# A sparse-input network kernel: the first tiles come as one slab on ScalarE's queue, with its opening, its seam and its end ordered anew

## The chip, the core and the metric

The kernel runs on one core of a Trainium2 chip. The core has five engines with queues of their own: TensorE (PE, whose weight loads are shown as PEld), VectorE (DVE), ScalarE (ACT), GpSimd (POOL) and SyncE (SP, which here only issues transfers). The metric is the device time of one execution in microseconds; lower is better. A profile is one execution with the hardware profiler on; its span runs from the first to the last instruction, and its own time is a little longer than the span.

## The reference

```python
wp = wfts @ ft_w.T + ft_b          # wfts, bfts: 1024 x 5120, nearly all zeros; ft_w: 257 x 5120
bp = bfts @ ft_w.T + ft_b
w, wpsqt = wp[:, :256], wp[:, 256:]
b, bpsqt = bp[:, :256], bp[:, 256:]
acc = stm * concat([w, b], 1) + (1 - stm) * concat([b, w], 1)
x = crelu(acc)                     # crelu: clip to 0..1
x = crelu(x @ l1_w.T + l1_b)       # 512 -> 32
x = crelu(x @ l2_w.T + l2_b)       # 32 -> 32
x = x @ l3_w.T + l3_b              # 32 -> 1
return x + (wpsqt + bpsqt) * (stm - 0.5)
```

All of it is float32. The large work is the product of 2048 rows (white and black) with 256 of the 257 columns of `ft_w`; column 257 (`psqt`) is a weighted sum over the features of each row.

## The kernel before, in words

**Tiles.** The 1024 samples are done in two phases of 512. A phase has 20 slots, so there are 40 in all, numbered s = 0 to 39. A slot is two tiles of 128 features by 1024 columns (512 samples, white and black), 1 MB in all, in `x_raw`, a ring of six slots. The weights come in chunks of four feature tiles (512 KB, `w_raw`, a ring of two) and only in phase 0: they stay in SBUF as two parts, `w_hi` (rounded, by ScalarE) and `w_lo` (what rounding left, by VectorE), so that two fast products give the float32 result.

**One slot.** TensorE does 16 products of 512 columns (2 tiles, 2 halves of the outputs, 2 blocks, high and low part; line 617). Its input `x_cast` is a rounded copy of `x_raw`, in a ring of four: VectorE makes the even slots' copies (line 480), ScalarE the odd ones' (line 427), and the copy of slot s waits until slot s-4 is through. For psqt VectorE adds each tile, times its weights, into `psq_acc` (two instructions per slot, line 492); three pairs of slots (4 and 5, 6 and 7, 12 and 13) leave this to TensorE instead (`psq_products`, line 631). ScalarE checks for each pair of slots that the input's low 16 bits are zero (`check_low_bits`, line 420). A place in the ring of six is loaded anew only after its copy, its check and its psqt sum are done (`load_slot`).

**The opening.** SyncE begins with half of weight chunk 0, then tile 1, the chunk's other half, tile 2 and so on; ScalarE's queue loads tile 0 (line 429). The first four slots come as single tiles and are copied tile by tile (`cast_first`, line 502). Eight products of a constant (line 670, `WARM`) run before data is there. VectorE sets up psqt's weights after all eight tiles' copies, and adds the psqt of slots 0 to 3 only in the turns of slots 4 to 7.

**The seam.** Phase 0's results are taken up while TensorE is in phase 1: VectorE sums psqt before slot 20, mixes white and black in two runs of five instructions in the turns of slots 23 and 24 (lines 247 to 259), and TensorE does the layers ahead of slots 25, 27 and 29 (`PE_LAYERS`). The biases come in as products of one row (lines 300, 307, 321). From slot 26 (`PSQ_FIRST`) VectorE does a slot's psqt before its copy.

**The flag.** Ahead of slot 36 (`PE_FLAG`) TensorE adds up the checks (line 699), and all engines read the result: were a low bit set, a general path would run. With these inputs it does not. The sum waits for all 20 checks, and VectorE issues it only behind its last psqt sum.

**The end.** The last three slots are done output block by output block, each taken up by ScalarE and VectorE as it is done, and then the layers of phase 1 follow, and a copy and a store by ScalarE.

The order on each engine is written out by hand; the tables at the head of the kernel (`FIRST`, `ACT_CAST`, `PE_PAIRS`, `PE_LAYERS` and the others) set it.

## Time and profile before

| | |
|---|---|
| median of 3 runs | 181.5 us (179.94, 181.5, 181.71) |
| the profiled execution's own time | 179.63 us |
| its span | 177.8 us |
| mean granted TensorE clock | 0.988 |
| PE, DVE, ACT busy | 165.0, 142.0, 120.9 us |
| moved | 48.18 MB, mean 271 GB/s |
| a load of one slot | 1024 KB; a tile or a weight chunk 512 KB; constants 309.5 KB |

Busy time is the time in which an engine had an instruction in work. TensorE's products overlap in the pipe, so a product's listed duration is longer than the distance to the next; the pace is read from the distances between starts. Where rows of several engines stand together, the idle time in square brackets names what the engine waited for.

### The profile page before, as it was taken

The numbers are of one execution on the slowest core, as the hardware profiler recorded it, in microseconds if no ns is written. First come the engines' busy times: TensorE is split into PE (matmuls) and PEld (weight loads), VectorE is DVE, ScalarE is ACT, GpSimd is POOL, SyncE is SP. The second block draws the span as 40 slices with busy tenths as digits, with TensorE's granted clock in tenths as the row PEclk, the third lists the DMA queues.
The fourth block names the chain that finished last, engine by engine and source line by source line (L and its number), as shares of the span: only waits on it lengthen the run. The fifth ranks groups of instructions, "written<-read, shape, count | busy, mean of one in ns | idle before, by whom it ended". The sixth has DMA issues, their size and how long they took to land.

```text
span 177.8 us, 2100 instructions
## 1 busy us (share of the span) xinstructions
PE 165.0 (93%) x798; PEld 127.7 (72%) x798; DVE 142.0 (80%) x156; ACT 120.9 (68%) x79; POOL 2.1 (1%) x9
## 2 busy tenths in 40 slices
PE   7599999999999999999999997779999999599992
PEld 2388877676788868887788865558788886487870
DVE  0455897979792999999999999999999988154671
ACT  2355698959599799999999663907596979801110
POOL 4000000000000000000000000000000000000000
PEclk9999999999999999999999999999999999789999
DMA  4999979699999999999995629997294800000000
GB/s 125 394 413 411 427 265 418 216 405 372 423 431 419 411 416 370 431 415 411 420 391 238 236 31 405 337 335 308 50 416 147 338 0 0 2 0 4 4 0 0
DMA packets 8235, 48.18 MB, mean 271 GB/s; under 512 B 920, under 2 KB 928, under 8 KB 3616
## 3 DMA queue, kind: packets, MB, share of 16 engines
q1 hardware_dynamic: 8064, 47.51, 67.5%
q10 hardware_dynamic: 160, 0.53, 1.0%
q8 instruction: 7, 0.11, 0.3%
q14 instruction: 4, 0.03, 0.0%
HBM read 48.03 MB, written 0.00 MB: 270 GB/s over the span
## 4 chain that ended last, share of the span: by engine, by line
PE 27%; DVE 13%; issue 10%; ACT 3%; DVEq 0%; ACTq 0%
PE bank L617 24%; DVE psq_acc L492 5%; ACT low_bits L420 3%; DVE x_cast L480 3%; PE bank L314 1%; DVE diff L251 1%; DVE hidden L253 1%; DVE diff L247 1%; DVE hidden L255 1%; DVE psq_acc L269 1%; PE bank L327 0%; PE bank L334 0%; DVE psq_acc L273 0%; DVE psq_acc L490 0%; DVE hidden L281 0%
## 5 line engine op out<-in xcount | busy, mean ns | idle before, releaser
L617 PE MATMUL bank<-x_cast,w_hi 128*128 128x512 f32 x320 | 103.3, 401 | 3.6 <-DVE x_cast L502 1.9
L617 PE MATMUL bank<-x_cast,w_lo 128*128 128x512 f32 x320 | 101.3, 394 | 0.0
L492 DVE SCALAR_TENSOR_TENSOR psq_acc<-x_raw,con,psq_acc 128x1024 f32<-128x1024 f32 x64 | 78.0, 1277 | 0.0
L617 PEld LDWEIGHTS bank<-x_cast,w_hi 128*128 128x128 f32 x320 | 60.0, 191 | 20.9 <-issue 4.6
L420 ACT ACTIVATE low_bits<-x_raw 128x4096 uint8<-128x4096 uint16 x20 | 72.4, 3621 | 0.4 <-DMA x_raw<-x 0.3
L617 PEld LDWEIGHTS bank<-x_cast,w_lo 128*128 128x128 f32 x320 | 61.2, 191 | 13.2
L427 ACT CAST x_cast<-x_raw 128x2048 fp32r<-128x2048 f32 x18 | 34.5, 1915 | 24.1 <-PE bank L617 17.9
L480 DVE CAST x_cast<-x_raw 128x2048 fp32r<-128x2048 f32 x18 | 22.0, 1222 | 5.2 <-DMA x_raw<-x 3.5
L472 DVE TENSOR_TENSOR w_lo<-w_raw,w_hi 128x1024 fp32r<-128x1024 f32 x9 | 11.0, 1222 | 4.7 <-ACT w_hi L411 4.7
L502 DVE CAST x_cast<-x_raw 128x1024 fp32r<-128x1024 f32 (+1 forms) x9 | 5.6, 633 | 10.3 <-DMA x_raw<-x 10.2
L411 ACT CAST w_hi<-w_raw 128x1024 fp32r<-128x1024 f32 x9 | 9.4, 1048 | 5.3 <-DMA w_raw<-w 5.3
L236 ACT ACTIVATE black<-bank,con 128x256 f32<-128x256 f32 (+1 forms) x6 | 3.3, 550 | 14.0 <-PE bank L617 14.0
L247 DVE SCALAR_TENSOR_TENSOR diff<-bank,con,black 128x256 f32<-128x256 f32 (+1 forms) x6 | 3.4, 571 | 6.1 <-ACT black L236 6.1
L670 PE MATMUL bank<-diff 128*128 128x512 bf16 x8 | 3.6, 631 | 1.3 <-POOL diff L400 1.3
L432 ACT CAST w_hi<-w_raw 128x256 fp32r<-128x256 f32 (+1 forms) x3 | 1.3, 476 | 5.0 <-DMA w_raw<-w 5.0
L420 ACT ACTIVATION_READ_ACCUMULATOR low_bits<-x_raw 128x1 f32 x20 | 3.9, 195 | 0.0
L289 ACT COPY y<-bank 128x128 f32<-128x128 f32 x2 | 0.5, 257 | 4.8 <-PE bank L334 4.8
L269 DVE TENSOR_TENSOR psq_acc<-psq_acc 128x1024 f32<-128x1024 f32 x2 | 2.5, 1226 | 1.7 <-issue 1.6
L255 DVE SCALAR_TENSOR_TENSOR hidden<-bank,con,diff 128x256 f32<-128x256 f32 (+1 forms) x6 | 3.4, 566 | 0.0
L259 DVE TENSOR_SCALAR hidden<-hidden 128x512 f32<-128x512 f32 (+1 forms) x6 | 3.1, 516 | 0.2
L251 DVE TENSOR_TENSOR diff<-diff,side 128x256 f32<-128x256 f32 (+1 forms) x6 | 3.1, 514 | 0.2
L253 DVE TENSOR_TENSOR hidden<-black,diff 128x256 f32<-128x256 f32 (+1 forms) x6 | 3.1, 514 | 0.2
(44 smaller groups left out, 32.4 us busy)
## 6 DMA issues: line engine op xcount, KB each, us to landing
x_raw<-x SPq DMA_DIRECT2D x36, 1024.0 KB, 6.8
w_raw<-w SPq DMA_DIRECT2D x9, 512.0 KB, 10.3
x_raw<-x SPq DMA_DIRECT2D x7, 512.0 KB, 9.2
x_raw<-x ACTq DMA_DIRECT2D x1, 512.0 KB, 5.4
w_raw<-w SPq DMA_DIRECT2D x2, 256.0 KB, 5.7
side<-stm SPq DMA_DIRECT2D x1, 512.0 KB, 7.4
con<-consts SPq DMA_DIRECT2D x1, 309.5 KB, 9.9
out<-y ACTq DMA_DIRECT2D x2, 2.0 KB
```

The source lines that it names most:

```text
L247: nc.vector.scalar_tensor_tensor(by_block(diff[:, n0:n1]), white, bias, by_block(black[:, m, n0:n1]), ALU.add, ALU.subtract).then_inc(mix_ ...
L251: nc.vector.tensor_tensor(diff[:, n0:n1], diff[:, n0:n1], sides, ALU.mult).then_inc(mix_step[run], 1)
L253: nc.vector.tensor_tensor(hidden0[:, m, n0:n1], black[:, m, n0:n1], diff[:, n0:n1], ALU.add).then_inc(mix_step[run], 1)
L255: nc.vector.scalar_tensor_tensor(by_block(hidden0[:, MT + m, n0:n1]), white, bias, by_block(diff[:, n0:n1]), ALU.add, ALU.subtract).then_i ...
L411: nc.scalar.copy(w_hi[:, c * KC:(c + 1) * KC, :], w_raw[:, c % W_RING]).then_inc(hi_ready, 1)
L420: nc.scalar.activation(low_bits[:, :, :], words.rearrange("p k (n h) -> p k n h", h=2)[:, :, :, 0], ACT.Copy, accum_out=low_sums[:, pair:p ...
L427: nc.scalar.copy(x_cast[:, s % CASTS], x_raw[:, s % RING]).then_inc(act_cast_ready, 1)
L472: nc.vector.tensor_tensor(w_lo[:, c * KC:(c + 1) * KC, :], w_raw[:, c % W_RING], w_hi[:, c * KC:(c + 1) * KC, :].bitcast(F32), ALU.subtrac ...
L480: nc.vector.tensor_copy(x_cast[:, s % CASTS], x_raw[:, s % RING]).then_inc(dve_cast_ready, 1)
L492: done = nc.vector.scalar_tensor_tensor(acc, x_raw[:, s % RING, kk], weight, acc, ALU.mult, ALU.add)
L502: nc.vector.tensor_copy(x_cast[:, t // KS, t % KS, cols], x_raw[:, t // KS, t % KS, cols]).then_inc(cast_first_ready, 1)
L617: return nc.tensor.matmul(bank[:, acc_bank(s // PER, m, b), :], (w_hi, w_lo)[part][:, k, m * P:(m + 1) * P], x_cast[:, s % CASTS, kk, b * ...
```

## The change

It has these parts; those about where bytes lie serve the first.

1. `w_raw` and `x_raw` become one tensor, with the weight chunk's tiles stored in reverse, so that weight tiles 0 and 1 and sample tile 0 are neighbours. The host sends these three as one array, `slab` (768 KB), loaded by one transfer on ScalarE's queue. SyncE's queue begins with tile 1.
2. `WARM` goes from 8 to 15.
3. Slot 4 is loaded and copied tile by tile too (`FIRST = 5`). Weight chunk 2 is loaded before it, as it was.
4. TensorE takes psqt of slots 0 to 3 (in two groups ahead of slot 4) in place of slots 4 to 7. VectorE takes each other slot's psqt in that slot's own turn. The set-up of psqt's weights moves ahead of the copy of tile 7.
5. ScalarE also makes slot 24's copy. In phase 1 it checks a pair of slots before it copies the pair's second slot.
6. VectorE copies before it adds psqt, up to slot 37. The layers of phase 0 stand ahead of slots 25, 29 and 33, and their output after slot 37.
7. In phase 0's layers the biases are added by VectorE (one instruction more for each of the two hidden layers) and by ScalarE's output copy; three products of one row go. In phase 1's they stay as products, both issued first, and the output has four rows: psqt goes there by four products one after the other, and the last layer is one product.

```diff
-WARM = 8
-FIRST = 4
+WARM = 15
+FIRST = 5
+FIRST_TILES = (slice(KC - 1, KC), slice(KC - KS, KC - 1), slice(0, KC - KS))
-ACT_CAST = {s for s in range(FIRST, SLOTS) if s % 2 == 1}
-PE_PAIRS = {7: (4,), 9: (6,), 15: (12,)}
+ACT_CAST = {s for s in range(FIRST, SLOTS) if s % 2 == 1} | {24}
+PE_PAIRS = {4: (0, 2), 15: (12,)}
-DVE_HIDDEN = (29, 31)
-PSQ_FIRST = 26
-PE_LAYERS = (25, 27, 29)
-ACT_OUTPUT = 33
+DVE_HIDDEN = (29, 33)
+PSQ_FIRST = 38
+PE_LAYERS = (25, 29, 33)
+ACT_OUTPUT = 37
...
+        def load_slab(eng):
+            eng.dma_start(raw[:, W_END - KS * HALF:W_END + WIDE], slab).then_inc(slab_landed, 16)
...
-            sp.dma_start(w_raw[:, 0, 0:KS], w[0][:, 0:KS]).then_inc(w_first_landed[0], 16)
             load_first(1)
-            sp.dma_start(w_raw[:, 0, KS:KC], w[0][:, KS:KC]).then_inc(w_first_landed[1], 16)
+            sp.dma_start(w_raw[:, w_place(0), 0:KC - KS], w[0][:, 0:KC - KS]).then_inc(w_first_landed, 16)
...
             load_first(7)
+            load_weights(2)
+            load_first(8)
+            load_first(9)
...
-            act.dma_start(x_raw[:, 0, 0], x[0][:, 0]).then_inc(x_first_landed[0], 16)
-            for part, tiles in enumerate((slice(0, 1), slice(1, KS), slice(KS, KC))):
-                act.wait_ge(w_first_landed[tiles.start // KS], 16)
+            load_slab(act)
+            act.wait_ge(slab_landed, 16)
+            for part, tiles in enumerate(FIRST_TILES):
+                if part == 2:
+                    act.wait_ge(w_first_landed, 16)
...
-                if s % 2 == 1 and s == SLOTS - 1:
+                if s % 2 == 1 and s > PER:
                     check_low_bits(s // 2)
                 if s in ACT_CAST:
                     cast_slot(s)
...
             for t in range(KS, FIRST * KS):
-                if t == 2 * KS:
-                    lo_part(1)
-                dve.wait_ge(x_first_landed[t], 16)
+                if t == 2 * KS or t == 4 * KS:
+                    lo_part(t // KC)
+                wait_tile(dve, t)
                 cast_first(t, slice(0, WIDE))
+                if t == 3 * KS:
+                    set_up_psq()
+            wait_landed(dve, FIRST - 1)
+            add_psq(FIRST - 1)
...
-                if s < 2 * FIRST:
-                    wait_landed(dve, s - FIRST)
-                    add_psq(s - FIRST)
-                elif s not in PE_PSQ:
+                if s not in PE_PSQ:
                     wait_landed(dve, s)
                     add_psq(s)
...
                     pe_psq(pe, 0)
-                    pe_l1_bias(pe)
                     for m in range(MT):
-                        last = pe_l1(pe, m, 0, BLKS)
+                        last = pe_l1(pe, m, 0, BLKS, m == 0)
                     last.then_inc(l1_done[0], 1)
-                    pe_l2_bias(pe)
```

VectorE at the seam, from the second mix on; before (L480 is a slot's copy, L492 half a slot's psqt, L247 to L259 a mix, L281 and L285 the hidden layers):

```order
L247 SCALAR_TENSOR_TENSOR diff<-bank,con,black 128x512
L251 TENSOR_TENSOR diff<-diff,side 128x512
L253 TENSOR_TENSOR hidden<-black,diff 128x512
L255 SCALAR_TENSOR_TENSOR hidden<-bank,con,diff 128x512
L259 TENSOR_SCALAR hidden<-hidden 128x2x512
L492 SCALAR_TENSOR_TENSOR psq_acc<-x_raw,con,psq_acc 128x1024 x6
L480 CAST x_cast<-x_raw 128x2048
L492 SCALAR_TENSOR_TENSOR psq_acc<-x_raw,con,psq_acc 128x1024 x4
L480 CAST x_cast<-x_raw 128x2048
L281 TENSOR_SCALAR hidden<-bank 128x128
```

and now, from the second mix on (L536 is the copy, L548 the psqt, L307 and L310 the first hidden layer):

```order
L269 SCALAR_TENSOR_TENSOR diff<-bank,con,black 128x512
L273 TENSOR_TENSOR diff<-diff,side 128x512
L275 TENSOR_TENSOR hidden<-black,diff 128x512
L277 SCALAR_TENSOR_TENSOR hidden<-bank,con,diff 128x512
L281 TENSOR_SCALAR hidden<-hidden 128x2x512
L548 SCALAR_TENSOR_TENSOR psq_acc<-raw,con,psq_acc 128x1024 x4
L536 CAST x_cast<-raw 128x2048
L548 SCALAR_TENSOR_TENSOR psq_acc<-raw,con,psq_acc 128x1024 x4
L536 CAST x_cast<-raw 128x2048
L548 SCALAR_TENSOR_TENSOR psq_acc<-raw,con,psq_acc 128x1024 x2
L307 TENSOR_SCALAR hidden<-bank,con 128x128
```

Slot 26's copy stood behind six psqt instructions and stands behind four; the copy of slot 24, which stood ahead of this mix, is gone from the engine.

VectorE at its last slots, before:

```order
L480 CAST x_cast<-x_raw 128x2048
L492 SCALAR_TENSOR_TENSOR psq_acc<-x_raw,con,psq_acc 128x1024 x4
L480 CAST x_cast<-x_raw 128x2048
L492 SCALAR_TENSOR_TENSOR psq_acc<-x_raw,con,psq_acc 128x1024 x2
L570 TENSOR_REDUCE low_sum<-low_sums 128x1
```

and now:

```order
L536 CAST x_cast<-raw 128x2048
L548 SCALAR_TENSOR_TENSOR psq_acc<-raw,con,psq_acc 128x1024 x6
L536 CAST x_cast<-raw 128x2048
L548 SCALAR_TENSOR_TENSOR psq_acc<-raw,con,psq_acc 128x1024 x2
L633 TENSOR_REDUCE low_sum<-low_sums 128x1
```

The copies are those of slots 36 and 38. Between them stand six psqt instructions in place of four, since slot 36's now follows its copy.

SyncE's queue at the opening, now:

```order
L410 DMA raw<-x 128x1024
L413 DMA raw<-w 128x512
L410 DMA raw<-x 128x1024
L396 DMA raw<-w 128x1024
L410 DMA raw<-x 128x1024 x3
L419 DMA con<-consts 128x498
```

Ahead of these a load of weights, 128x512, stood first before; it is now part of the slab on ScalarE's queue.

## Rows read from the trace of the kernel before

**Rows 1.** The page: the span in 40 slices of 4.45 us, tenths busy, and GB/s.
```profile
DVE  0455897979792999999999999999999988154671
GB/s 125 394 413 411 427 265 418 216 405 372 423 431 419 411 416 370 431 415 411 420 391 238 236 31 405 337 335 308 50 416 147 338 0 0 2 0 4 4 0 0
```
**Rows 2.** The page, a group: count, busy us, mean ns of one, idle before and releaser.
```profile
L617 PE MATMUL bank<-x_cast,w_hi 128*128 128x512 f32 x320 | 103.3, 401 | 3.6 <-DVE x_cast L502 1.9
```
**Rows 3.** Waits by engine: who waited for whom, us in total, times, longest.
```profile
ACT x_cast L427 <- PE bank L617: 17.9, 6, 6.0
...
PE bank L327 <- DVE hidden L281: 2.6, 2, 2.2
PE bank L699 <- DVE low_sum L570: 2.5, 1, 2.5
PE bank L617 <- DVE x_cast L480: 1.1, 1, 1.1
```
**Rows 4.** Windows: stretch, length, busy PE, PEld, DVE, ACT, POOL, clock, DMA, GB/s.
```profile
8.90:22.20 13.30, 13.30 (x58) 10.89 (x58) 8.68 (x16) 7.79 (x5) 0.00 (x0) 1.00 1.03 417
153.30:156.70 3.40, 3.40 (x10) 2.69 (x9) 1.62 (x3) 1.45 (x1) 0.00 (x0) 0.52 0.01 2
```
**Rows 5.** Timeline of the opening: start us, us, engine, line, operation.
```profile
1.32 3.60 PE L670 MATMUL bank<-diff 128*128 128x512 bf16 x8 [1.32 <-POOL diff L400]
...
5.72 0.71 ACT L432 CAST w_hi<-w_raw 128x256 fp32r<-128x256 f32 x2 [3.25 <-DMA w_raw<-w]
...
6.21 0.76 DVE L502 CAST x_cast<-x_raw 128x512 fp32r<-128x512 f32 x2 [6.21 <-DMA x_raw<-x]
...
6.78 2.04 PE L617 MATMUL bank<-x_cast,w_hi 128*128 128x512 f32 x4 [1.86 <-DVE x_cast L502]
...
7.50 0.69 DVE L502 CAST x_cast<-x_raw 128x1024 fp32r<-128x1024 f32 x1 [0.19 <-DMA x_raw<-x]
...
10.10 1.09 PE L617 MATMUL bank<-x_cast,w_hi 128*128 128x512 f32 x4
11.02 1.09 PE L617 MATMUL bank<-x_cast,w_lo 128*128 128x512 f32 x4
```
**Rows 6.** Timelines of SP's queue, DVE and PE around slots 6 and 10.
```profile
24.30 2.71 SPq L356 DMA_DIRECT2D x_raw<-x  x2
...
45.94 1.23 DVE L480 CAST x_cast<-x_raw 128x2048 fp32r<-128x2048 f32 x1 [1.29 <-DMA x_raw<-x]
...
46.56 0.61 PE L617 MATMUL bank<-x_cast,w_lo 128*128 128x512 f32 x2
47.32 0.70 PE L617 MATMUL bank<-x_cast,w_hi 128*128 128x512 f32 x2
```
**Rows 7.** Timeline of PE ahead of slot 25.
```profile
103.10 0.48 PE L300 MATMUL bank<-ones,con 1*128 1x128 f32 x2
103.52 0.43 PE L303 MATMUL bank<-psq,pick 128*32 128x128 f32 x8
```
**Rows 8.** The chain that ended last, its first VectorE piece, and VectorE's timeline at slot 26.
```profile
80.75 1.24 DVE psq_acc L269
...
109.50 1.22 DVE L480 CAST x_cast<-x_raw 128x2048 fp32r<-128x2048 f32 x1
```
**Rows 9.** Timelines of DVE, ACT and PE, from slot 33's start to the flag.
```profile
139.99 1.23 DVE L480 CAST x_cast<-x_raw 128x2048 fp32r<-128x2048 f32 x1 [0.41 <-PE bank L617]
141.13 4.87 DVE L492 SCALAR_TENSOR_TENSOR psq_acc<-x_raw,con,psq_acc 128x1024 f32<-128x1024 f32 x4
...
148.38 2.48 DVE L492 SCALAR_TENSOR_TENSOR psq_acc<-x_raw,con,psq_acc 128x1024 f32<-128x1024 f32 x2
...
145.42 3.62 ACT L420 ACTIVATE low_bits<-x_raw 128x4096 uint8<-128x4096 uint16 x1
...
150.15 0.61 PE L617 MATMUL bank<-x_cast,w_lo 128*128 128x512 f32 x2
153.22 0.19 PE L699 MATMUL bank<-ones,low_sum 128*1 128x1 f32 x2 [2.46 <-DVE low_sum L570]
```

More of the change, by code:

```diff
@@ L111, with build @@
 PAIRS = pairs_until(SLOTS)
-def build(nc, x, w, consts, stm, out):
+def build(nc, slab, x, w, consts, stm, out):
     with ExitStack() as ctx:
@@ L148, in build, with w_place, tile_place @@
         bank = ctx.enter_context(nc.psum_tensor("bank", [P, 8, COLS], F32))
+        W_END = W_RING * KC * HALF
+        w_raw = raw[:, 0:W_END].rearrange("p (j k n) -> p j k n", k=KC, n=HALF)
+        x_raw = raw[:, W_END:].rearrange("p (j k n) -> p j k n", k=KS, n=WIDE)
+        def w_place(c):
+            return (c + 1) % W_RING
+        def tile_place(k):
+            return k // KC * KC + KC - 1 - k % KC
         def acc_bank(phase, m, b):
@@ L164, in build @@
         side_landed = sem("side_landed")
-        x_first_landed = [sem(f"x_first_landed{i}") for i in range(FIRST * KS)]
-        w_first_landed = [sem(f"w_first_landed{i}") for i in range(2)]
+        slab_landed = sem("slab_landed")
+        x_first_landed = [sem(f"x_first_landed{i}") for i in range(1, FIRST * KS)]
+        w_first_landed = sem("w_first_landed")
         x_landed = [sem(f"x_landed{j}") for j in range(RING)]
@@ L191, in build @@
         black_ready = [sem(f"black_ready{r}") for r in range(RUNS)]
+        hidden_step = [sem(f"hidden_step{r}") for r in range(RUNS)]
         mix_step = [sem(f"mix_step{r}") for r in range(RUNS)]
@@ L209, in build, with wait_tile @@
         g_cast_zeroed = sem("g_cast_zeroed")
+        def wait_tile(eng, t):
+            if t == 0:
+                eng.wait_ge(slab_landed, 16)
+            else:
+                eng.wait_ge(x_first_landed[t - 1], 16)
         def wait_landed(eng, s):
             if s < FIRST:
-                for landed in x_first_landed[KS * s:KS * (s + 1)]:
-                    eng.wait_ge(landed, 16)
+                for t in range(KS * s, KS * (s + 1)):
+                    wait_tile(eng, t)
             else:
@@ L287, in act_output @@
         def act_output(act, unit, run):
             act.wait_ge(y_done[run], 1)
-            nc.scalar.copy(y[:, :], Y_BANK).then_inc(y_ready[run], 1)
-            act.wait_ge(y_ready[run], 1)
             rows = out[unit * UNIT:(unit + 1) * UNIT].rearrange("(q c) a -> q (c a)", q=QUARTERS)
-            act.dma_start(rows, y[0:P:HID, :]).then_inc(out_landed[run], 16)
+            if run == 1:
+                nc.scalar.activation(y[0:QUARTERS, :], Y_ROWS, ACT.Identity,
+                                     bias=con[0:QUARTERS, C_B + 2:C_B + 3]).then_inc(y_ready[run], 1)
+                act.wait_ge(y_ready[run], 1)
+                act.dma_start(rows, y[0:QUARTERS, :]).then_inc(out_landed[run], 16)
+            else:
+                nc.scalar.activation(y[:, :], Y_BANK, ACT.Identity,
+                                     bias=con[:, C_B + 2:C_B + 3]).then_inc(y_ready[run], 1)
+                act.wait_ge(y_ready[run], 1)
+                act.dma_start(rows, y[0:P:HID, :]).then_inc(out_landed[run], 16)
@@ L327, in pe_l2 @@
                 done = nc.tensor.matmul(L2_BANK[quarter(q), :], con[quarter(q), C_W2:C_W2 + HID],
-                                        hidden1[quarter(q), :], start=False, stop=True, skip_group_check=True)
+                                        hidden1[quarter(q), :], start=(run != 1), stop=True, skip_group_check=True)
             done.then_inc(l2_done[run], 1)
@@ L332, in pe_l3 @@
             pe.wait_ge(hidden2_ready[run], 1)
-            for q in range(QUARTERS):
-                done = nc.tensor.matmul(Y_BANK[quarter(q), :], con[quarter(q), C_W3:C_W3 + HID],
-                                        hidden2[quarter(q), :], start=False, stop=True, skip_group_check=True)
+            if run == 1:
+                done = nc.tensor.matmul(Y_ROWS, con[:, C_W3_ROWS:C_W3_ROWS + QUARTERS], hidden2[:, :],
+                                        start=False, stop=True, skip_group_check=True)
+            else:
+                for q in range(QUARTERS):
+                    done = nc.tensor.matmul(Y_BANK[quarter(q), :], con[quarter(q), C_W3:C_W3 + HID],
+                                            hidden2[quarter(q), :], start=False, stop=True, skip_group_check=True)
             done.then_inc(y_done[run], 1)
+        def load_slab(eng):
+            eng.dma_start(raw[:, W_END - KS * HALF:W_END + WIDE], slab).then_inc(slab_landed, 16)
         block = ctx.enter_context(nc.Block())
@@ L444, in _ @@
                     hi_part((s + 1) // CH_SLOTS)
-                if s % 2 == 1 and s < SLOTS - 1:
+                if s % 2 == 1 and s < PER:
                     check_low_bits(s // 2)
```

144 lines of the change are left out of this document (83 added, 61 removed).

## The prediction, made before the changed kernel had run

> **What bounds the kernel now.** I read the page's busy shares first. TensorE works for 165 of 177.8 us, so only three things can shorten the run: the time until it starts, the time in which it has nothing to do or runs slowly, and work taken from it. Its main work is 640 products of 512 columns, in two groups of 320, one with each part of the weights, of which one is shown [rows 2]; the listed 401 ns overlap in the pipe. The true pace is read from starts: four products from 10.10 to 11.02 us, 0.23 us each [rows 5], so a slot of 16 takes 3.65 us and all 40 take 146 us.
>
> Next the waits, TensorE's alone [rows 3]: 2.2 us for the first hidden layer (its product ahead of slot 27 wants what VectorE does only in the turn of slot 29), 2.5 us for the flag, 1.1 us for one copy by VectorE. The windows add what waits don't list: after the flag the granted clock was 0.52 for 3.4 us [rows 4], TensorE at the lower of its two levels, 1.2 GHz, after 2.5 us of idling; the work of 1.8 us took 3.4. In the timeline of the opening [rows 5] TensorE's first product starts at 6.78, and two groups of four last until 10.10: 0.42 us each, the pace of the 1.2 GHz level. The eight products from 1.32 to 4.92 had that pace too, and about 2 us of idling followed them.
>
> The last view is the supply. The page's GB/s slices [rows 1] stand above 370 from the second on, as far as slot 20 is loaded, at 93 us, but for two: 265 and 216, at 22 to 27 and 31 to 36 us. The queue of loads stood still in them: slot 6's load is issued at 24.30 [rows 6], behind slot 0's psqt, which VectorE does only in slot 4's turn. What follows is late: slot 10's copy begins at 45.94, on landing, and TensorE starts that slot at 47.32 where the pace would give 46.56 + 0.46 = 47.02 [rows 6].
>
> **The change, part by part.** Gains are written with a minus.
>
> *The slab.* Before, weights of tiles 0 and 1 (256 KB, SP's queue) and sample tile 0 (512 KB, ACT's queue) landed at about 5.7 and 6.15 us, tile 1 at about 7.45 by the casts that waited for them [rows 5]; the first product came 0.6 us after tile 0. Now the same 768 KB come on one queue while tile 1 starts on the other at the same moment. Ends: 6.15, were the slab served first; 7.45, when all 1,280 KB had landed before. I take 7.45, since two queues that start together have to share and the sum is the same. The first product then comes at 8.05, 1.27 later (+1.3). The row shows that ACT's tile and SP's small load landed nearly together; the Trainium skill, "DMA: Bandwidth & Descriptors", section "Queues, rings and completion order", has each DMA engine go round the queues packet by packet, and by that rule too the slab's 128 rows would end with tile 1's 128. By it the sum is the one taken; without it 1.3 us less.
>
> *WARM 15.* Eight warm-ups lasted 3.6 us at the slow pace [rows 5], 0.42 us from one to the next; 15 last until 7.9 at most, so that TensorE is hardly idle before 8.05. After the flag, and after 6.78, the pace rose 3.1 to 3.4 us into unbroken work [rows 4, 5]; from 1.32 on that is reached before 8. So all main products should run at 2.4 GHz: the first eight take 1.84 in place of 3.32 (-1.5). Opening: 8.05 + 1.84 = 9.9 against 10.10, -0.2. Ends: -1.5 (slab first), +1.3 (slab late and the clock still low).
>
> *Slots 4 to 20.* Slots 0 to 3 give their psqt to TensorE ahead of slot 4, at about 22.5 us, so that slot 6's load goes out some 1.2 us and slot 7's some 3 us sooner, and the queue, which still has slot 5 and weights to move then, does not run dry. From 8.9 on it moves 417 GB/s [rows 4], where a pair of slots with its weights (2.62 MB in 7.3 us) takes 360, so the lead grows. TensorE started four slots of this stretch late (4, 8, 10 and 20, slot 10 by 0.3 [rows 6]), with about 0.1 more each for the start from standing. I take -1.4 for them; ends 0 and -1.9. The two groups' products on TensorE only move: three before, three now. VectorE has as much psqt as before, but without standing still early: slices 5 to 12 show it at 7 to 9 tenths, and at 2 in the thirteenth [rows 1].
>
> *Seam, slot 25.* Three one-row products go; one takes 0.42 from start to start [rows 7]: -1.2. The biases return as two VectorE instructions on 128 columns, an eighth of what one psqt instruction works on in 1.2 us [rows 9], and inside ScalarE's output copy; what waits for them stands slots later: 0.
>
> *Seam, slot 26.* TensorE waited 1.1 us for this copy [rows 3]. Between the psqt sum at 80.75 and the copy at 109.50 [rows 8] VectorE worked without a break. Slot 24's copy leaves (1.15) and slot 26's psqt (4.87 / 2 = 2.4 [rows 9]) moves behind the copy: 3.6 us earlier. TensorE comes earlier itself by 0.2 + 1.4 + 1.2 = 2.8, so VectorE would need 3.9. Its upstream work moves forward too, by the 1.6 up to slot 20 at least, giving 5.2 against 3.9: the wait goes, -1.1, with some 1.3 us to spare. ScalarE takes slot 24's copy; ahead of its copies it stood 17.9 us waiting for TensorE [rows 3], several times what one copy can cost: 0.
>
> *Seam, slots 27 to 33.* The second layer now waits until slot 29, the third until 33; VectorE does the hidden layer in the turn of slot 29 as before, and its copies lead TensorE by up to three slots, so the result is there when TensorE comes to 29. -2.2.
>
> *The flag.* ScalarE's last check began behind check 18, itself begun at 145.42 and 3.62 long [rows 9]. Now check 18 comes ahead of copy 37, which lets check 19 begin where check 18 did, and end near 149.2, before slot 36 (150.15 + 0.46 = 150.6). But VectorE becomes the later one. In the old times: copy 36 at 139.99, 1.15 until the next, six psqt at 1.2 (7.3), copy 38 (1.15), two more psqt (2.5), 152.1; with 0.2 for the sum, the flag's product starts at 152.3 in place of 153.22 [rows 9]. TensorE idles 1.7 in place of 2.6: -0.9. Is the clock kept? It was lost over the 2.5 us here, but kept over the 2.2 ahead of slot 27: the whole span's mean clock is 0.988, and the one slow stretch (3.4 x 0.48 of 177.8 us) makes 0.009 of the missing 0.012. With 1.7 I take it as kept: -1.6. Ends for both: 0 and -4.2.
>
> *The end.* Biases first: no longer between psqt and the second half. But psqt's four products now go one after the other, where they ran side by side in 0.43, as ahead of slot 25 [rows 7]: at most four times that, +1.3, less the 0.42 of the bias product that goes. Much of it lies beside VectorE's last mix, for which TensorE waits there. Taken as 0; ends -0.4, +0.9.
>
> **Sum.** -0.2 - 1.4 - 1.2 - 1.1 - 2.2 - 0.9 - 1.6 = -8.6 us. The profiled execution took 179.63 (span 177.8), which gives 171.0 (span 169.2). The median of the runs is 181.5, 1.9 above that execution, and one run of three is at 179.94; from the median it would be 172.9. I forecast 171.5, nearer the profiled execution, whose rows I use.
>
> **Rivals.**
> 1. *The clock falls all the same*, at the opening or at the flag. For: the two idle lengths, kept at 2.2 and lost at 2.5, are close to each other, so that length alone may not decide. Against: 1.7 is shorter than both. Price +1.6 at the flag, +1.5 at the opening: 173.1, or 174.6 for both.
> 2. *VectorE still sets the start of slot 20*, because its work upstream does not come forward. For: it is at 9 tenths from the fourteenth slice on [rows 1]. Against: its earlier idling goes. Then the 1.6 up to slot 20 are given back there; slot 26's copy, 3.6 sooner, just keeps up with the 2.3 that are left. 173.1; and were it late a second time by the 1.1 it was before [rows 3], 174.2.
> 3. *Supply, on the other side.* By 8.9 us 2.3 MB had moved: 125 and 394 GB/s over 4.45 us each [rows 1]. Phase 0 needs 27.05 MB (20 slots, 10 chunks, constants, the row of sides). Without stalls slot 19 would start near 79 and want its data 1.9 sooner, at 77.1, so 1.1 less for landing, 76. At 417 GB/s the last byte moves at 68.2; the gain is untouched. The single slice of 370 would give 75.8, still in time. Below 314 it would come 11 us late, more than all the gain, and the kernel would be slower by over 1%: at 300, 24.75 MB take 82.5 us and end at 91.4, 15.4 late, 171.5 + 15.4 = 186.9. That needs the two slices of 265 and 216 to be a weakness of the transfers, and not the halted queue. The halted issue at 24.30 speaks against it. The Trainium skill, "DMA: Bandwidth & Descriptors", section "Specifications", names a limit of about 358 GB/s from HBM for a core. By that rule phase 0 would end 2.0 us late, with a time of 173.5; this trace moved 417, so it does not bind here.
> 4. *Nothing much*: other waits, off TensorE's list now, take the place of those removed; 179.6 to 181.5.
>
> **Chances.** Forecast 0.60; clock 0.13; VectorE 0.12; a supply limit between 358 and 400 (about 173.5) 0.06; supply under 314 0.04; nothing 0.05. The range for the forecast with its bounds is 169 to 173.5; the clock and VectorE cases reach 174.6, and with the median's 1.9 on top 176.5. I give 168.8 to 176.5. A difference of less than 1% can't be told from none here. Faster by over 1%: 0.90 (the first four cases, less a little); same 0.05; slower 0.05.
>
> **What would show it.** First product near 8.0 us and the tenth slot's start near 45.5; no GB/s slice under 350 between 9 and 60 us; pace 0.23 us from the first product on; no wait of TensorE for line 371 (the second layer) or for slot 26's copy; one wait of 1.5 to 2 us for the flag, with VectorE's last psqt as its cause; granted clock 1.0 after it. The prediction is wrong if the slices of 265 and 216 come back, if TensorE waits in slots 21 to 28, or if the product after the flag runs at 0.43 us.

## The result: 171.4 us, and the profile after

| | before | after |
|---|---|---|
| median, measured side by side (4 runs each) | 180.72 us (179.52 to 181.71) | 171.44 us (170.57 to 172.23) |
| ratio, 95% interval | | 0.949 (0.940 to 0.957) |
| the profiled execution, its span | 179.63, 177.8 us | 171.76, 170.0 us |
| mean granted clock in it | 0.988 | 0.987 |

The forecast was 171.5. The two profiled executions are 7.8 us of span apart, where the sum had 8.6; the medians are 9.3 apart. Where those 1.5 us between lie is told under the clock, below. All medians are over all runs of a kernel, and the ratios leave out a run that lies over 1.5% above the kernel's fastest.

The page of the changed kernel: busy time with its share of the span, then the span in 40 slices of 4.25 us (the answer to [rows 1]).
```profile
PE 161.6 (95%) x791; PEld 126.9 (75%) x791; DVE 140.8 (83%) x158; ACT 122.9 (72%) x80; POOL 2.2 (1%) x10
...
DVE  0346797999991999999999999999999999625681
...
PEclk9999999999999999999999999999999999599998
...
GB/s 147 359 382 417 424 360 403 418 417 402 424 420 422 414 415 253 428 422 422 422 422 386 141 131 374 301 347 384 324 322 386 25 0 2 0 0 4 4 0 0
```
The slices of 265 and 216 GB/s are gone; up to 63 us none from the second on is under 359. There is one new dip, 253 at 64 to 68 us. The loads are then so far ahead that they wait for places in the ring (SyncE's queue waited 7.6 us for TensorE's psqt group and 5.3 us for a check), and TensorE waits for none of them. The clock still has its dip, in the 35th slice.

TensorE's waits (who waited for whom, us in total, times, longest), to be set beside [rows 3]:
```profile
PE bank L760 <- DVE low_sum L633: 2.4, 1, 2.4
...
PE bank L680 <- DVE x_cast L580: 0.8, 1, 0.8
PE bank L680 <- issue: 0.5, 1, 0.5
```
The waits for a copy and for the first hidden layer at the seam are gone. The wait for the flag is there as before, 2.4 us against 2.5, where 1.7 was predicted.

The opening, in the timeline (start us, us, engine, line, operation, idle time before it):
```profile
1.32 5.35 PE L731 MATMUL bank<-diff 128*128 128x512 bf16 x15 [1.32 <-POOL diff L453]
...
6.91 0.77 DVE L580 CAST x_cast<-raw 128x512 fp32r<-128x512 f32 x2 [6.91 <-DMA raw<-slab]
...
7.48 1.17 PE L680 MATMUL bank<-x_cast,w_hi 128*128 128x512 f32 x4 [0.81 <-DVE x_cast L580]
...
8.49 1.07 PE L680 MATMUL bank<-x_cast,w_lo 128*128 128x512 f32 x4
...
9.40 1.07 PE L680 MATMUL bank<-x_cast,w_hi 128*128 128x512 f32 x4
...
12.39 0.69 DVE L580 CAST x_cast<-raw 128x1024 fp32r<-128x1024 f32 x1 [1.83 <-DMA raw<-x]
```
The slab lands at 6.9, and from the first product on four products take 0.9 to 1.0 us where the first two groups took 1.5 to 1.8 [rows 5].

TensorE at slots 20, 25, 29 and 33, the same columns:
```profile
82.44 0.62 PE L680 MATMUL bank<-x_cast,w_hi 128*128 128x512 f32 x2
...
100.66 0.43 PE L349 MATMUL bank<-psq,pick 128*32 128x128 f32 x8
100.91 1.06 PE L362 MATMUL bank<-hidden,con 128*32 128x128 f32 x32
101.89 0.74 PE L680 MATMUL bank<-x_cast,w_hi 128*128 128x512 f32 x2
...
116.62 0.42 PE L371 MATMUL bank<-hidden,con 32*32 32x128 f32 x8
...
131.70 0.42 PE L382 MATMUL bank<-hidden,con 32*32 32x128 f32 x8
132.05 0.73 PE L680 MATMUL bank<-x_cast,w_hi 128*128 128x512 f32 x2
```
None of them has a bracket: TensorE comes to each and goes on. Slot 20's start was 84.77 before. At slot 25 psqt and the layer take 1.23 us (100.66 to 101.89); they took 2.61 (103.10 in [rows 7] to 105.71).

The last stretch before the flag, VectorE, ScalarE and TensorE, to be set beside [rows 9]:
```profile
133.55 1.22 DVE L536 CAST x_cast<-raw 128x2048 fp32r<-128x2048 f32 x1
134.68 7.26 DVE L548 SCALAR_TENSOR_TENSOR psq_acc<-raw,con,psq_acc 128x1024 f32<-128x1024 f32 x6
141.86 1.22 DVE L536 CAST x_cast<-raw 128x2048 fp32r<-128x2048 f32 x1
143.00 2.48 DVE L548 SCALAR_TENSOR_TENSOR psq_acc<-raw,con,psq_acc 128x1024 f32<-128x1024 f32 x2
145.39 0.17 DVE L633 TENSOR_REDUCE low_sum<-low_sums 128x1 f32<-128x20 f32 x1
...
138.27 1.10 ACTq L335 DMA_DIRECT2D out<-y  x1
139.50 3.62 ACT L474 ACTIVATE low_bits<-raw 128x4096 uint8<-128x4096 uint16 x1 [1.26 <-issue]
...
145.61 0.19 PE L760 MATMUL bank<-ones,low_sum 128*1 128x1 f32 x2 [2.39 <-DVE low_sum L633]
145.73 1.22 PE L680 MATMUL bank<-x_cast,w_hi 128*128 128x512 f32 x2
146.75 1.05 PE L680 MATMUL bank<-x_cast,w_lo 128*128 128x512 f32 x2
```
Slot 36's copy has no bracket. Before, VectorE waited 0.41 for TensorE there; now it starts 1.85 us after TensorE has come to slot 33 (131.70), when the place for it was free. VectorE works without a break from 77.7 to 145.4 and is late. ScalarE's last check ends at 143.1, early enough. The products behind the flag stand 0.43 us apart again, at a granted clock of 0.50. That is one of the three signs of being wrong that the prediction named; the other two stayed away.

### The profile page after: what moved, and what is told of

The parts are those of the page before. It is cut to its first block, busy times and chain, and to the rows that moved or that the text cites. A ratio compares the mean times of both kernels' runs of the same rounds, so it can differ in the third digit from the quotient of the medians.

```text
span 170.0 us, 2094 instructions
## 1 busy us (share of the span) xinstructions
PE 161.6 (95%) x791; PEld 126.9 (75%) x791; DVE 140.8 (83%) x158; ACT 122.9 (72%) x80; POOL 2.2 (1%) x10
## 4 chain that ended last, share of the span: by engine, by line
DVE 26%; issue 16%; PE 11%; ACT 0%; DVEq 0%; ACTq 0%
DVE psq_acc L548 13%; PE bank L680 10%; DVE x_cast L536 6%; DVE diff L273 1%; DVE diff L269 1%; DVE hidden L275 1%; DVE hidden L277 1%; DVE psq_acc L291 1%; DVE psq_acc L295 0%; DVE psq_acc L546 0%; PE bank L362 0%; DVE hidden L281 0%; ACT black L258 0%; PE bank L371 0%; PE bank L378 0%
## 5 line engine op out<-in xcount | busy, mean ns | idle before, releaser
L548 DVE SCALAR_TENSOR_TENSOR psq_acc<-raw,con,psq_acc 128x1024 f32<-128x1024 f32 x64 | 78.2, 1280 | 0.2 <-DMA raw<-x 0.2
L474 ACT ACTIVATE low_bits<-raw 128x4096 uint8<-128x4096 uint16 x20 | 72.4, 3619 | 4.5 <-DMA raw<-x 3.1
L481 ACT CAST x_cast<-raw 128x2048 fp32r<-128x2048 f32 x19 | 36.3, 1911 | 8.2 <-PE bank L680 5.5
L536 DVE CAST x_cast<-raw 128x2048 fp32r<-128x2048 f32 x16 | 19.5, 1222 | 0.7 <-DMA raw<-x 0.7
L580 DVE CAST x_cast<-raw 128x1024 fp32r<-128x1024 f32 (+1 forms) x11 | 6.9, 642 | 10.4 <-DMA raw<-slab 6.9
L528 DVE TENSOR_TENSOR w_lo<-raw,w_hi 128x1024 fp32r<-128x1024 f32 x9 | 11.0, 1221 | 4.9 <-ACT w_hi L465 4.9
L465 ACT CAST w_hi<-raw 128x1024 fp32r<-128x1024 f32 x9 | 9.4, 1046 | 6.3 <-DMA raw<-w 6.3
L731 PEld LDWEIGHTS bank<-diff 128*128 128x128 bf16 x15 | 1.9, 131 | 4.3 <-issue 2.5
L474 ACT ACTIVATION_READ_ACCUMULATOR low_bits<-raw 128x1 f32 x20 | 3.8, 192 | 0.0
L362 PE MATMUL bank<-hidden,con 128*32 128x128 f32 x64 | 3.4, 275 | 0.4 <-DVE hidden L281 0.4
L281 DVE TENSOR_SCALAR hidden<-hidden 128x512 f32<-128x512 f32 (+1 forms) x6 | 3.1, 516 | 0.2
```

The costliest lines, as they stand in the source:

```text
L465: nc.scalar.copy(w_hi[:, c * KC:(c + 1) * KC, :], w_raw[:, w_place(c)]).then_inc(hi_ready, 1)
L474: nc.scalar.activation(low_bits[:, :, :], words.rearrange("p k (n h) -> p k n h", h=2)[:, :, :, 0], ACT.Copy, accum_out=low_sums[:, pair:p ...
L481: nc.scalar.copy(x_cast[:, s % CASTS], x_raw[:, s % RING]).then_inc(act_cast_ready, 1)
L528: nc.vector.tensor_tensor(w_lo[:, c * KC:(c + 1) * KC, :], w_raw[:, w_place(c)], w_hi[:, c * KC:(c + 1) * KC, :].bitcast(F32), ALU.subtrac ...
L536: nc.vector.tensor_copy(x_cast[:, s % CASTS], x_raw[:, s % RING]).then_inc(dve_cast_ready, 1)
L548: done = nc.vector.scalar_tensor_tensor(acc, x_raw[:, s % RING, kk], weight, acc, ALU.mult, ALU.add)
```

## The experiments

Each kernel was measured beside the kernel before on the same chip; each ratio is to it, with its 95% interval. Three groups were run, with medians of the kernel before of 180.02, 180.14 and 181.08. The names tell what is changed: a_ starts from the changed kernel, b_ from the kernel before; c_best starts from a_best. The changed kernel itself ran in the first group only, so differences between groups are rougher than the ratios inside one. To lose the clock means here that the granted clock falls to the 1.2 GHz level for some microseconds.

### Where does the wait for the flag come from?

**The changed kernel once more**, as the base of the group.

> The changed kernel once more, as the measure for the others of this group. Theory W (VectorE works without a break from the psqt sum ahead of slot 20 to the flag, so that the flag's time is set by it, wherever TensorE waits before): 171.4 us, a wait of TensorE of 2.3 to 2.5 us ahead of slot 36, the clock lost after it in some executions and kept in others (a difference of about 1.5 us between executions). The rival, theory S (each wait of TensorE is a cost of its own, and the waits add up): the same here.

Measured: 171.57 us, 0.953 (0.945 to 0.962). The wait for the flag is 2.46. So the profile of the changed kernel is no odd one.

**The layers back at slots 25, 27 and 29**, so that TensorE itself waits at slot 27:
```diff
-DVE_HIDDEN = (29, 33)
+DVE_HIDDEN = (29, 31)
-PE_LAYERS = (25, 29, 33)
+PE_LAYERS = (25, 27, 29)
```


> The changed kernel with the layers of phase 0 ahead of slots 25, 27 and 29 again. The first hidden layer is there at 112.7 us in the changed kernel, TensorE comes to slot 27 at 109.4, so it waits about 3.4 us there under both theories. Theory W: VectorE's work is not lengthened, so the wait of 2.4 us for the flag goes, and with it the loss of clock: 0.9 us more to 0.6 us less than the changed kernel, 170.8 to 172.3. Theory S: the wait of 3.4 us comes on top: 174.8.

Measured: 174.49 us, 0.969 (0.962 to 0.976). Its waits, TensorE's and one of VectorE's:
```profile
PE bank L371 <- DVE hidden L310: 3.5, 1, 3.5
...
PE bank L760 <- DVE low_sum L633: 1.3, 1, 1.3
...
DVE x_cast L536 <- PE bank L680: 3.9, 3, 1.8
```
The time is theory S's within 0.3 us, and outside theory W's range. The wait at 27 is longer than before (3.5), since TensorE comes there sooner. The time does not vanish into the flag's wait: the kernel is 2.9 us slower, so what VectorE does from slot 27 to the flag is no fixed chain. Theory W is right in one thing: the flag's wait falls from 2.46 to 1.29, and VectorE now waits for TensorE at three copies, so it has no arrears. Then 1.29 us are left, from the order alone: six psqt between two copies, two more behind the second. In the changed kernel that share is smaller, since TensorE also does the third layer ahead of slot 33. There TensorE needs 11.52 us from its coming to slot 33 (131.70) to being ready for the flag (145.61 - 2.39), and VectorE 12.06 from copy 36 to the flag's product. So the 2.39 are 0.54 of order and 1.85 of arrears, which VectorE makes good fully only while TensorE stands.

**The sum of the checks ahead of slot 39's psqt:**
```diff
+                if s == SLOTS - 1:
+                    dve.wait_ge(low_checked, SLOTS // 2)
+                    nc.vector.reduce_sum(low_sum[:, :], low_sums[:, :], AXIS_X).then_inc(low_sum_ready, 1)
                 if s not in PE_PSQ:
...
-            dve.wait_ge(low_checked, SLOTS // 2)
-            nc.vector.reduce_sum(low_sum[:, :], low_sums[:, :], AXIS_X).then_inc(low_sum_ready, 1)
```


> The changed kernel with the sum of the checks moved ahead of VectorE's last two psqt instructions (those of slot 39). ScalarE's last check ended at 143.2 us and TensorE was ready at 143.1. Theory W: the flag's product comes 2.2 us sooner, TensorE waits about 0.4 us, the clock stays at its upper level: 2.0 to 3.6 us less than the changed kernel, 168.0 to 169.4. If instead ScalarE's check set the flag (the rival for this place): no more than 0.3 us less.

Measured: 168.22 us, 0.936 (0.929 to 0.943), 3.35 less than the changed kernel beside it.
```profile
143.15 0.17 DVE L628 TENSOR_REDUCE low_sum<-low_sums 128x1 f32<-128x20 f32 x1 [0.34 <-ACT low_bits L474]
...
143.38 0.19 PE L761 MATMUL bank<-ones,low_sum 128*1 128x1 f32 x2 [0.24 <-DVE low_sum L628]
143.50 0.73 PE L681 MATMUL bank<-x_cast,w_hi 128*128 128x512 f32 x2
144.07 0.63 PE L681 MATMUL bank<-x_cast,w_lo 128*128 128x512 f32 x2
```
The sum's place in VectorE's order was what held the flag. Now the last check sets the flag, and it costs 0.24. The products behind it keep the fast pace. All four runs had a mean clock of 0.997 or 1.0.

**Slot 28's copy by ScalarE as well** (`ACT_CAST | {24, 28}`): one copy of 1.15 us less for VectorE, the order near the flag left as it is.

> The changed kernel with slot 28's copy on ScalarE too, which takes 1.15 us from VectorE ahead of the flag and gives ScalarE 1.9 us. Theory W: the flag comes 1.1 us sooner, 170.3, and 168.9 where the clock is then kept. Theory S: no wait of TensorE stood at slot 28, so 171.4; and more, if ScalarE's check becomes the later one.

Measured: 170.43 us, 0.946 (0.938 to 0.954).
```profile
144.98 0.19 PE L760 MATMUL bank<-ones,low_sum 128*1 128x1 f32 x2 [1.45 <-DVE low_sum L633]
145.10 0.73 PE L680 MATMUL bank<-x_cast,w_hi 128*128 128x512 f32 x2
```
The wait is 1.0 shorter, about the copy's length: taken off VectorE far upstream, it still arrives at the flag, because VectorE has no pause between. The arrears shrink and do not go: copy 36 begins at 132.92, 0.91 us after TensorE came to slot 33 (132.01), where it was 1.85. After 1.45 us of idling the clock held.

### The opening and the supply

**Without the slab** (tile 0 alone on ScalarE's queue, weights of tiles 0 and 1 first on SyncE's, all else as changed):
```diff
+            sp.dma_start(w_raw[:, w_place(0), KC - KS:KC], w[0][:, KC - KS:KC]).then_inc(w_head_landed, 16)
             load_first(1)
...
-            load_slab(act)
-            act.wait_ge(slab_landed, 16)
+            act.dma_start(x_raw[:, 0, 0], x[0][:, 0]).then_inc(slab_landed, 16)
+            act.wait_ge(w_head_landed, 16)
```


> The changed kernel with the slab undone alone: the weights of tiles 0 and 1 go first on SyncE's queue again and sample tile 0 alone on ScalarE's; the 15 warm-ups and all else stay. In the changed kernel the slab landed at 6.9 us and sample tile 3 at 12.4, where they landed at 6.2 and 12.0 before. Theory P (the slab costs a little): first product at 6.8, all at the upper level of the clock, tile 3 at 12.0, slot 4 some 0.4 us sooner, 171.2. Theory Q (the slab is what earns the opening's gain): first product no sooner than 7.5 and 0.5 us or more later at slot 4, 172 or above.

Measured: 170.44 us, 0.945 (0.940 to 0.950); span 169.2 against 170.0 with the slab.
```profile
6.07 0.76 DVE L582 CAST x_cast<-raw 128x512 fp32r<-128x512 f32 x2 [6.07 <-DMA raw<-x]
...
6.64 1.17 PE L682 MATMUL bank<-x_cast,w_hi 128*128 128x512 f32 x4
...
11.87 0.69 DVE L582 CAST x_cast<-raw 128x1024 fp32r<-128x1024 f32 x1 [1.86 <-DMA raw<-x]
```
Tile 0 lands 0.84 us sooner, tile 3 0.52 sooner, and that half microsecond reaches slot 4 (the psqt group ahead of it starts at 21.94, with the slab at 22.44) and the flag (its product at 144.99 against 145.61). So in the traces the slab costs 0.5 to 0.6 us. The medians say 1.0, but they are of different groups and their intervals overlap. The slab gives no gain; the rest of the redesign carries it.

**WARM back to 8:**

> The changed kernel with 8 warm-ups in place of 15. First product at 7.5 us as in the changed kernel, after 2.6 us of idling, and eight products at 0.43 us: slot 4 some 1.3 us later, 172.9. If the clock stayed up over that idling, or the later landings of tiles 2 and 3 hid the slow products: 171.6.

Measured: 173.49 us, 0.963 (0.957 to 0.968), 2 us slower than the changed kernel.
```profile
7.57 2.05 PE L680 MATMUL bank<-x_cast,w_hi 128*128 128x512 f32 x4 [2.65 <-DVE x_cast L580]
9.41 1.91 PE L680 MATMUL bank<-x_cast,w_lo 128*128 128x512 f32 x4
11.12 1.91 PE L680 MATMUL bank<-x_cast,w_hi 128*128 128x512 f32 x4
12.82 1.42 PE L680 MATMUL bank<-x_cast,w_lo 128*128 128x512 f32 x4
14.08 1.09 PE L680 MATMUL bank<-x_cast,w_hi 128*128 128x512 f32 x4
```
After 2.65 us of idling the slow pace lasted some 6 us, about fourteen products, where the kernel before had about seven [rows 5]. The group ahead of slot 4 starts at 25.09, 2.65 later. The granted clock reads 1.00 over this stretch, as it does over the slow products of rows 5: in these openings only the distances show the slow pace.

**The kernel before with WARM 15 alone:**

> The kernel before with 15 warm-ups in place of 8, and nothing else. The first product stays at 6.8 us and runs at the upper level of the clock: the first slot ends 1.5 us sooner, tile 3 (landed at 12.0) takes 0.3 of it, and slots 4 to 10 have the late loads: between 0.5 and 1.3 us less, 179.2. In the changed kernel the same step was worth 2.0 us in the medians; if it is worth as much here: 178.1.

Measured: 180.97 us, 0.997 (0.992 to 1.002), 10 runs: no gain.
```profile
6.73 1.17 PE L617 MATMUL bank<-x_cast,w_hi 128*128 128x512 f32 x4 [0.51 <-DVE x_cast L502]
...
22.97 0.70 PE L617 MATMUL bank<-x_cast,w_hi 128*128 128x512 f32 x2 [0.87 <-DVE x_cast L480]
```
TensorE ran fast from 6.73 on and stood at slot 4 until 22.97; in the kernel before that slot starts at 23.02. The data sets slot 4, and its one load and one copy give the whole gain back. The profile of the kernel with the checks moved (b_checks, below) says the same with eight warm-ups: after 1.87 us of idling it happened to run at the fast pace from 6.79 on, and slot 4 still started at 23.04. In the changed kernel slot 4 comes tile by tile; only there are the warm-ups worth 2 us.

**The kernel before with psqt of slots 0 to 3 on TensorE ahead of slot 4**, and each other slot's in its own turn:
```diff
-PE_PAIRS = {7: (4,), 9: (6,), 15: (12,)}
+PE_PAIRS = {4: (0, 2), 15: (12,)}
...
-                if s < 2 * FIRST:
-                    wait_landed(dve, s - FIRST)
-                    add_psq(s - FIRST)
-                elif s not in PE_PSQ:
+                if s not in PE_PSQ:
```


> The kernel before with one part of the change alone: TensorE takes the psqt of slots 0 to 3 ahead of slot 4 in place of that of slots 4 to 7, and VectorE takes each other slot's in its own turn. Theory F (the places of the ring come free sooner, and the supply's two halts go): the loads of slots 6 and 7 near 23 and 24 us, no slice of GB/s under 340 between 9 and 60 us, VectorE's psqt sum at the seam 3 us sooner (77.7), slot 20 1.3 us sooner, no wait for slot 26's copy, 1.6 us ahead of slot 27 in place of 2.2: 3.0 us less than before. Theory M (the pairs only move): the same as before within 0.5 us.

Measured: 177.26 us, 0.982 (0.976 to 0.988), 2.9 less.
```profile
GB/s 120 379 414 412 427 296 367 421 401 405 425 420 418 416 331 368 427 422 420 422 407 159 213 178 340 416 324 168 190 287 300 174 0 0 2 0 4 4 0 0
```
The slices of 265 and 216 are 296 and 367 here, and the one after is 421. They were the halted queue and not a weakness of the transfers. Slot 6's load still goes out only at 24.15, which is why the first of them stays. Beside the order of the checks, below, this is the largest gain of a single part.

### The seam and the checks, one at a time in the kernel before

**The check ahead of the copy in phase 1:**
```diff
-                if s % 2 == 1 and s == SLOTS - 1:
+                if s % 2 == 1 and s > PER:
                     check_low_bits(s // 2)
```


> The kernel before with ScalarE's check of a pair moved ahead of the copy of the pair's second slot in phase 1, and nothing else. The last check then ends near 149.2 us and VectorE's last psqt at 150.9, so VectorE is the later one; TensorE is ready at 150.6, and the flag's product comes at 151.3 in place of 153.2: a wait of 0.5 us in place of 2.5, and the clock kept: 3.5 us less than before, 176.6. If the order of ScalarE's work at the flag is not what sets it: as before.

Measured: 177.54 us, 0.979 (0.969 to 0.989). The flag's wait is 0.24.
```profile
149.28 1.23 DVE L480 CAST x_cast<-x_raw 128x2048 fp32r<-128x2048 f32 x1 [1.25 <-PE bank L617]
...
153.03 0.19 PE L699 MATMUL bank<-ones,low_sum 128*1 128x1 f32 x2 [0.24 <-DVE low_sum L570]
```
In this profile the clock fell at slot 27 (after 2.18 us of idling), so that TensorE came to slot 36 some 2 us later than before and the wait alone proves little. But slot 38's copy had even to wait 1.25 us for TensorE, and the one run at full clock took 175.6, 4.2 less than the runs of the kernel before with one loss (179.8): about the wait of 2.5 and the clock of 1.6. So this part alone seems to earn all that the flag has to give, by one run and one profile, where VectorE has psqt of slot 36 ahead of that slot's copy and no arrears. The change gives up both.

**The layers at 25, 29 and 33, the output after 37:**

> The kernel before with the layers of phase 0 ahead of slots 25, 29 and 33 (and VectorE's second hidden layer and ScalarE's output copy in the turns of slots 33 and 37), and nothing else. TensorE's wait of 2.2 us ahead of slot 27 goes. Theory S (the waits add up): 2.3 us less, 177.8, with the wait for the flag as it was, since ScalarE's copies, which hold its checks, waited for TensorE 1.6 to 6 us each and so come forward with it. Theory W (the time returns at the flag in full): 180.1.

Measured: 179.30 us, 0.992 (0.988 to 0.996), 10 runs: 1.8 less.
```profile
152.74 0.19 PE L699 MATMUL bank<-ones,low_sum 128*1 128x1 f32 x2 [3.75 <-DVE low_sum L570]
```
and ScalarE in the same kernel:
```profile
147.26 0.25 ACT L289 COPY y<-bank 128x128 f32<-128x128 f32 x1
147.54 1.10 ACTq L292 DMA_DIRECT2D out<-y  x1
148.77 3.62 ACT L420 ACTIVATE low_bits<-x_raw 128x4096 uint8<-128x4096 uint16 x1 [1.26 <-issue]
```
The wait at slot 27 is gone, 2.2 us. But the output's copy and store now stand ahead of ScalarE's last check and push it back by 1.5 us (from 147.26 to 148.77); the flag's wait grows by 1.3, and its product starts only 0.5 before that of [rows 9]. Runs with one loss of the clock say the same (median 179.1 against 179.8). The rest of the 1.8 may be that slot 27 is no longer a place where the clock can fall; no run separates it. The clock has another story here: it fell at the opening, with TensorE at work since 6.71, and stood at 0.50 from 7.8 to 11.2; at the flag it stood there for 6.8 us, twice as long as in the kernel before.

### Versions built from this

**The sum still earlier, ahead of slot 38's copy, and the output after slot 39:**

> The changed kernel with the sum of the checks moved ahead of VectorE's copy of slot 38, and phase 0's output copy and store moved behind ScalarE's last check and copy. The sum moved less far (ahead of slot 39's psqt) gave 168.2 us, with 0.24 us of waiting left at the flag, for ScalarE's check. Now that check ends 1.4 us sooner, at 141.8 us, and the flag's product is ready at 142.2, before TensorE comes (143.1): 167.8 us. If VectorE's copy of slot 38 is then late for its slot: 168.2 or more.

Measured: 168.08 us, 0.933 (0.929 to 0.938). TensorE has no wait for the flag; the gain over the sum alone (168.22) can't be told from nothing.

**The same without the slab:**

> The last version (sum of the checks ahead of slot 38's copy, output store last on ScalarE) with the slab undone as well. Undoing the slab alone brought slot 4 forward by 0.4 us in the trace and the median by 1.0 us; the flag's wait was already gone. If the two are independent: 0.4 to 1.0 us less than 168.1, so 167.1 to 167.7. If the earlier start only meets VectorE's backlog at the end of phase 0: 168.1.

Measured: 167.33 us, 0.927 (0.918 to 0.935), span 165.1, the fastest of all, in a later group.
```profile
PE 160.1 (97%) x791; PEld 125.8 (76%) x791; DVE 140.8 (85%) x158; ACT 122.9 (74%) x80; POOL 2.2 (1%) x10
...
6.49 1.17 PE L683 MATMUL bank<-x_cast,w_hi 128*128 128x512 f32 x4
...
142.49 0.19 PE L763 MATMUL bank<-ones,low_sum 128*1 128x1 f32 x2
```
TensorE now works for 160 of 165 us.

## Why the prediction was right, point by point

The total came within 0.1 us of the median, and in part by luck: the terms did not come so close, and what was missed on one side was made up on the other. By the two profiled executions:

| term | predicted | measured | from |
|---|---|---|---|
| opening | -0.2 | -0.7 | third group of four at 9.40 against 10.10 |
| slots up to 20 | -1.4 | -1.6 | 82.44 against 84.77, less the opening |
| slot 25 | -1.2 | -1.4 | 1.23 against 2.61 |
| slot 26 | -1.1 | -1.3 | wait gone, with the start from standing |
| slots 27 to 33 | -2.2 | -2.4 | the same |
| flag | -0.9 | -0.1 | 2.39 against 2.46 |
| clock after the flag | -1.6 | 0 | lost in both, for 3.4 us each |
| end, and small gaps | 0 | -0.3 | the remainder |
| sum | -8.6 | -7.8 | spans 170.0 and 177.8 |

**Opening.** The slab landed at 6.91, between my ends of 6.15 and 7.45. By then 1.58 MB had moved (147 GB/s over 4.25 us, 359 over 2.66), which is the slab, tile 1 and the weights behind it (1.57 MB). So the queues did share, as assumed, but the same amount had moved sooner than I had it: I had taken the time at which tile 1 was copied before, when 1.74 MB had moved, for the time at which these 1,280 KB (1.31 MB) had. The Trainium skill, "DMA: Bandwidth & Descriptors", section "Queues, rings and completion order", with its turns packet by packet, agrees with the sharing; its use for the size was no better than mine. The pace was the fast one from the first product on, as predicted. The prediction read the slow pace of the kernel before as the 1.2 GHz level; its own window [rows 4] has a granted clock of 1.00 from 8.90 on, while products stood over 0.3 us apart until 10.10. So the pace is shown, the granted clock there is not.

**Slots 4 to 20** went as said, for the reason said: loads for slots 6 and on went out from 23.20 where one had stood until 24.30 [rows 6], and the kernel before with that part alone shows it. **Rival 3**, the supply, is refuted: from 21 to 38 us the slices are 360, 403, 418 and 417 GB/s where two of 265 and 216 had been. The limit of about 358 GB/s in the Trainium skill, "DMA: Bandwidth & Descriptors", section "Specifications", does not bind here; slices of 417 to 428 contradict it for a core that runs alone.

**The seam.** All three terms held. Each vanished wait was worth some 0.2 more than its listed length. At slot 26 the first pair of products after the stop took 0.58 until the next (110.77 to 111.35), where 0.45 is the pace: a start from standing, which I had counted at slots 4 to 20 and forgot here. The rest is small gaps. Slot 26's copy began at 102.90 and was through near 104.1; TensorE came to the slot at 105.65, so there were 1.6 us to spare where I had 1.3.

**Flag: the step that failed.** I took copy 36 from [rows 9] at 139.99 as fixed to TensorE's slot 33, because it had waited for TensorE there. It had done so only because TensorE stood 3.3 us at slots 26 and 27, in which VectorE caught up. I took these waits away in the two terms before and did not carry their loss to VectorE. On this stretch VectorE needs 5.9 to 6.5 us for a pair of slots where TensorE takes 7.3, and so it makes up its arrears slowly. The copies of slots 28, 30, 32, 34 and 36 begin at 108.82, 115.27, 121.19, 127.63 and 133.55, which is 8.2, 6.0, 4.6, 3.3 and 1.85 us after their places in the ring came free (at 100.66 for slot 28, 131.70 for slot 36). One more pair would nearly have brought it level; in the kernel before, where TensorE stood for 3.3 us, it was level. The rest of the working, 12.3 us from copy 36 to the flag's product, measured 12.06. The length of the order was right, its start was not. Layers at 27 (no arrears, 1.29 in place of 2.4) and the copy by ScalarE (arrears of 0.91, 1.45) show it from both sides.

**Clock: rival 1, and why the median still hit.** In the profiled execution the clock fell after the flag's 2.39 us. That is rival 1 (0.13) in its effect and not in its case: it had the clock fall after 1.7 us, and the idling was not shortened. The waits ahead of slot 27 and the flag:

| idle time of TensorE, us | granted clock after it |
|---|---|
| 1.29 (layers at 27, flag), 1.45 (copy 28, flag) | kept |
| 2.16 (pairs, slot 27), 2.20 (before, slot 27) | kept |
| 2.18 (checks, slot 27), 2.20 (WARM 15 in before, slot 27) | lost |
| 2.27 (no slab), 2.39, 2.46, 2.46 (after, after again, before), 2.45, 2.45 (pairs, WARM 15 in before); flag | lost |
| 2.41 (WARM 8, flag) | kept |
| 3.55 (layers at 27), 3.75 (layers in before, flag) | lost |

Between 2.16 and 2.46 us length does not decide: 2.20 at the same place in two kernels that differ only in warm-ups kept it once and lost it once. The losses have two lengths: 3.4 us in most of these, 6.8 at the flag in the pairs and the layers in before. (The opening with WARM 8 is not in the table: its eight warm-ups all had the slow pace, so nothing was lost over the 2.65 us.) The runs show it too. Of the 33 runs of the kernel before that stood beside the experiments, 14 had a mean clock of 0.987 to 0.990 (median 179.8), 16 one of 0.979 to 0.981 (median 181.3) and 3 one of 0.97: it loses the clock once or more in every run. The mean does not tell where: 0.98 can be two losses of 3.4 us (WARM 15 in before: slot 27 and flag) or one long one (the pairs), and 0.97 took no longer than 0.98 (median 181.1); there the opening's slow pace may have been recorded too, as in the profile of the layers in before. Of the eight of the changed kernel, five had 0.987 to 0.990 (median 171.9) and three 0.997 or 1.0 (170.9). Like against like, with one loss in each, it is 7.9 us, as in the two profiles. The other 1.4 of the medians' 9.3 go with the clock: the wait at slot 27, a second place to lose it, is gone, and at the flag it is kept in some runs. How much is due to each is not shown. So the term was of the right size, but it is earned by part of the runs and not by the profiled one. The first median of the kernel before, 181.5, 1.9 above its profiled execution, fits the same count (two losses against one), but no clock of those three runs is on record. The forecast hit because the terms up to the flag gained 1.3 more than predicted, the end and small gaps 0.3 more, flag and clock 2.4 less, and 171.5 had been set 0.5 above the sum. The Trainium skill, "TensorE: Matmul & The Clock Gate", section "What's actually happening", calls the warm-up run-variable. These runs agree: with the same eight warm-ups and 1.86 and 1.87 us of idling behind them, the first four products took 1.84 us in the kernel before and 1.00 in b_checks. They show the same for the loss.

**Rival 2** (VectorE sets the start of slot 20) is out: its sum of psqt came at 77.68 against 80.75 [rows 8], 3.1 us sooner, and slot 20 started without a gap. **Rival 4** is out with the result. **The end** was 0, as taken.

What stays open: what decides between kept and lost at 2.16 to 2.46 us; what slot 4 by tiles, slot 24's copy by ScalarE and the biases on VectorE are worth each, since none ran alone and their terms are read from the two traces; and how much of the difference with and without the slab is its landing, and how much the lower 359 and 382 GB/s in its second and third slices (383 and 416 without it).

## What to carry to other kernels

When an edit takes away waits of the bounding engine, list what the other engines did in them: an engine that seemed to keep pace may only have been catching up, and the wait comes back at the next place where the two meet. Put the small instruction that a whole engine waits for ahead of bulk work in the waiting order (here a sum of 0.2 us ahead of psqt work of 2.5 us: 3.35 us). A faster start pays only as far as the next data are there: fifteen warm-ups gave nothing with slot 4 as one load, and 2 us with it in tiles.

## What the runs showed of the hardware

- The same idle time of TensorE, 2.16 to 2.46 us, sometimes costs the clock and sometimes does not (2.20 did both); 1.29 and 1.45, one execution each, did not.
- The granted clock stood at 0.50 for 3.4 us in most losses and for 6.8 us in two (b_pairs and b_layers, flag).
- At the opening the slow pace lasted some 6 us with WARM 8 and 3.3 in the kernel before, while the profile's granted clock read 1.00. With the same eight warm-ups it was absent in b_checks, and in b_layers the first four products were fast and the clock then fell, to 0.50 until 11.2 us.
- A store issued by ScalarE kept its next instruction from starting for 1.26 us, listed as "issue", in both kernels where a check followed it.
- Two queues that started together shared: 768 KB on one, beside 512 and 256 KB on the other, were there at 6.9 us; 512 KB on the one, beside 256 and 512 KB on the other, at 6.1.
